# First stage of a two-layer graph kernel: linear maps with features on partitions, Sigmoid as one instruction, W applied first in round two, splits and norm by groups of tiles

## The chip, the cores and the metric

The kernel runs on one core of a Trainium2 chip. The metric is the time on the device of one execution, in microseconds (us). Several executions are timed, and their median counts. One further execution is recorded by the hardware profiler, and every duration below is from that record.

## The reference, cut to what matters

N = 2708 nodes have D = 128 features each, and `adj` is a 2708 x 2708 matrix of zeros and ones. The change touches layer 0 alone:

```python
neigh1 = adj @ x
x1 = swish(neigh1 @ W + b)
neigh2 = adj @ x1
x2 = swish(neigh2 @ W + b)
x = layernorm(x + x2)
```

Here `swish(z) = z * sigmoid(z)`. Layer 1 is attention over all nodes with 128 heads of width 8, and takes the rest of the time. It is the same before and after.

## The kernel before, in words

The program is a row of blocks. Each block gives every engine its own list of instructions, and all engines meet at a barrier before the next one. `layer0` is the first stage and the subject here; `project` makes the queries, keys and values; `weigh` and `attend` are the attention, in a loop over heads; `finish` ends the program. No scheduler stands between this text and the engines: an engine runs its list in the order written, and the waits on semaphores are written out.

The nodes lie in T = 22 tiles of 128 rows (the last has 20). The columns of `adj` are cut into 6 chunks of CH = 452, each of which fills most of one of the 8 banks of the matmul memory `ps`.

Stage one goes like this. SyncE (SP) loads W, b, and x in one transfer for 21 tiles and a small one for the last (L130 to L134). GpSimd (POOL) writes zeros to `ident`, makes the identity matrix of it with `affine_select` (L145), and then issues four transfers for each tile of `adjT`, which turn float32 into bf16 on the way (L156, L157; the second half of the matrix lies in the tile `weight`, where later stages put other data, so the profile shows that name for it and for all scratch). To keep float32 accuracy with bf16 matmuls, x is split into three bf16 parts: ScalarE (ACT) casts all 22 tiles at once (L212), VectorE (DVE) subtracts (L244), ACT casts the remainder (L214), DVE subtracts again (L249). `aggregate` then runs 22 tiles x 3 parts x 6 chunks = 396 matmuls (L166) on TensorE (PE), which leave the sum with features on partitions. ACT copies three chunks of it to `nT` and DVE the other three (L218, L253).

`linear` (L178, L180) applies W by groups of four tiles: for each tile one narrow float32 matmul with a piece of `nT` as the weights, and a second one with one row that adds b. This puts nodes on partitions again. For each group DVE clamps (L260), ACT takes an exponential (L221), DVE adds one (L262), takes a reciprocal (L263) and multiplies (L264). A second round does the same with x1: split, aggregate, copy, linear, swish. Then, over all 22 tiles at a time, DVE adds x (L266), takes `bn_stats` (L268) and `bn_aggr` (L271), adds EPS (L273); ACT takes the root (L223), DVE the reciprocal (L275) and the normed tiles (L277). SP stores them as y1 (L137, L138) once all are normed. PE turns them (L202) and DVE copies them to `yT` (L281). The block ends for SP when y1 has landed.

The lines that fix the order around the change are the body of PE's list:

```python
aggregate(pe, True)
...
linear(pe, 0)
pe.wait_ge(split_act, 4)
pe.wait_ge(split_vec, 4)
aggregate(pe, False)
linear(pe, 1)
```

## Time and profile before

| | us |
|---|---|
| median of 3 runs (7486.58 to 7492.3) | 7489.78 |
| the profiled execution, its own time | 7491.24 |
| its span in the trace | 7489.4 |
| stage one, to the issue of the next stage's first load | 288.21 |

Times in the trace count from the start of the span. A row of the timeline gives the start, the duration, engine, line, operation, what is written and read, how many instructions are merged in the row, and in brackets how long the engine stood idle before and what ended that. A row of the table by stretches gives the stretch and its length, then busy time and number of instructions of PE, of PE's weight loads, DVE, ACT and POOL, then the granted clock of TensorE (1.00 is 2.4 GHz, 0.50 is 1.2 GHz), the busy share of the DMA engines and the GB/s that they moved. A row of the groups by line gives count, busy us and mean ns of one, then the idle time before them. One float32 matmul of the program is two records in the trace; a bf16 one is one.

### The profile page before, as it was taken

What the parts mean: (1) busy time and instruction counts of PE and PEld (TensorE: products, weight loads), DVE (VectorE), ACT (ScalarE), POOL (GpSimd) and SP (SyncE); (2) the same over time, 40 slices, a digit from 0 to 9 for tenths busy, and PEclk for the clock granted to TensorE, in tenths of its full rate; (3) what the DMA queues carried; (4) which work ended last, traced back from release to release, by engine and by line L of the source; (5) the groups of instructions that cost most, each with busy time, mean ns of one, the idle gap of its engine ahead of it and who ended that gap; (6) DMA issues with size and microseconds to landing.
All of it is one profiled execution on the core that took longest, in us unless ns stands there. A gap on an engine that the chain in (4) does not pass through costs nothing. (4 is left out here: it accounts for less than half of the span.)

```text
span 7489.4 us, 182433 instructions
## 1 busy us (share of the span) xinstructions
PE 6426.3 (86%) x63774; PEld 2032.6 (27%) x63774; DVE 6368.1 (85%) x6314; ACT 6969.4 (93%) x5801; POOL 6130.0 (82%) x2958
## 2 busy tenths in 40 slices
PE   7658888888888888888888888888888888888886
PEld 4322222222222222222222222222222222222224
DVE  2658888888888888888888888888888888888886
ACT  0249999999999999999999999999999999999994
POOL 2138888888888888888888888888888888888883
PEclk8779999999999999999999999999999999999998
DMA  4251111111111111111111111111111111111113
GB/s 87 82 182 28 23 27 23 27 23 27 24 27 23 27 24 27 25 25 27 23 27 23 27 23 27 23 27 23 27 24 27 23 27 24 27 26 24 27 24 95
DMA packets 559251, 253.69 MB, mean 34 GB/s; under 512 B 403989, under 2 KB 515506, under 8 KB 558214
## 3 DMA queue, kind: packets, MB, share of 16 engines
q1 hardware_dynamic: 546054, 227.07, 14.8%
q0 software_dynamic: 12288, 14.67, 1.1%
q8 instruction: 550, 9.01, 0.5%
q14 instruction: 359, 2.94, 0.1%
HBM read 195.10 MB, written 61.10 MB: 34 GB/s over the span
## 5 line engine op out<-in xcount | busy, mean ns | idle before, releaser
L671 POOL TENSOR_TENSOR prob<-prob,weight 128x904 f32<-128x904 f32 x2816 | 5982.5, 2124 | 835.8 <-ACT prob L725 835.8
L703 DVE SCALAR_TENSOR_TENSOR prob<-adj_a,scores 128x904 f32<-128x904 bf16 x5632 | 5918.0, 1093 | 761.9 <-PE scores L753 751.0
L728 ACT ACTIVATE prob<-prob 128x1808 f32<-128x1808 f32 x2816 | 5912.1, 2099 | 1.8 <-DVE prob L703 1.7
L770 PE MATMUL sums<-prob,v_aug 128*9 128x339 f32 x45088 | 3744.2, 449 | 3.8 <-POOL prob L671 1.7
L725 ACT ACTIVATE prob<-scores 128x904 f32<-128x904 f32 x2816 | 3690.0, 1310 | 24.4 <-PE scores L753 24.4
L753 PE MATMUL scores<-q_st,k_st 50*128 50x452 bf16 x16896 | 2634.4, 359 | 816.9 <-ACT prob L725 787.9
L753 PEld LDWEIGHTS scores<-q_st,k_st 50*128 50x128 bf16 x16896 | 809.4, 93 | 3485.8 <-ACT prob L725 1653.7
L770 PEld LDWEIGHTS sums<-prob,v_aug 128*9 128x9 f32 x45088 | 961.7, 89 | 1557.6 <-issue 1553.9
L473 POOL TENSOR_TENSOR parts<-weight,parts 128x1024 bf16<-128x1024 f32 (+1 forms) x44 | 93.7, 2131 | 354.1 <-DVE parts L453 347.4
L166 PE MATMUL ps<-adj_a,part 128*128 128x452 bf16 x528 | 147.8, 362 | 38.4 <-DVE part L249 38.4
L218 ACT COPY yT<-ps 128x452 f32<-128x452 f32 x6 | 2.8, 543 | 163.7 <-PE ps L166 163.7
L694 DVE COPY o_sb<-sums 128x339 f32<-128x339 f32 x257 | 131.3, 511 | 26.4 <-PE sums L770 5.5
L253 DVE COPY yT<-ps 128x452 f32<-128x452 f32 (+1 forms) x6 | 3.4, 621 | 157.3 <-PE ps L166 157.3
L420 ACT ACTIVATE parts<-ps 128x1024 bf16<-128x1024 f32 (+1 forms) x44 | 45.5, 1034 | 78.7 <-DMA k_d<-parts 50.9
L445 DVE SCALAR_TENSOR_TENSOR weight<-ps,parts 128x1024 f32<-128x1024 f32 (+1 forms) x44 | 53.6, 1219 | 56.7 <-ACT weight L423 47.7
L1019 ACT COPY zT<-ps 128x1024 f32<-128x1024 f32 (+1 forms) x22 | 21.6, 980 | 79.2 <-PE ps L991 79.2
L166 PE MATMUL ps<-weight,part 128*128 128x452 bf16 x264 | 94.9, 360 | 0.0
L389 PE MATMUL ps<-wk,yT 128*128 128x512 f32 (+1 forms) x88 | 55.0, 760 | 43.2 <-DVE weight L445 37.7
L166 PEld LDWEIGHTS ps<-adj_a,part 128*128 128x128 bf16 x528 | 51.5, 98 | 90.8 <-issue 42.7
L428 ACT COPY weight<-ps 128x1024 f32<-128x1024 f32 (+1 forms) x22 | 22.4, 1020 | 53.2 <-DMA v_d<-weight 53.2
L221 ACT ACTIVATE weight<-weight 128x512 f32<-128x512 f32 (+1 forms) x12 | 7.1, 594 | 62.4 <-DVE weight L260 62.4
L389 PE MATMUL ps<-wv,yT 128*128 128x512 f32 (+1 forms) x88 | 49.6, 692 | 15.9 <-ACT weight L428 15.9
(93 smaller groups left out, 863.4 us busy)
## 6 DMA issues: line engine op xcount, KB each, us to landing
k_st<-k_d SPq DMA_DIRECT2D x256, 126.9 KB
q_st<-q_d SPq DMA_DIRECT2D x1280, 21.2 KB
q_st<-q_d SPq DMA_DIRECT2D x1280, 21.1 KB
k_st<-k_d SPq DMA_DIRECT2D x256, 84.6 KB
k_d<-parts SPq DMA_DIRECT2D x10, 1536.0 KB
q_d<-parts SPq DMA_DIRECT2D x10, 1536.0 KB
o_d<-o_sb SPq DMA_DIRECT2D x903, 11.9 KB
z<-o_d SPq DMA_DIRECT2D x21, 576.0 KB, 5.5
```

The source lines that it names most:

```text
L166: last = nc.tensor.matmul(ps[:, c, 0:CH], part[k][:, t, :], chunk(keep, c // 3, t, c % 3), start=(t == 0 and k == 0), stop=(t == T - 1 and ...
L389: last = nc.tensor.matmul(ps[0:rows(t), bank + j, :], lhs, w[c][:, 512 * j:512 * (j + 1)], start=True, stop=True)
L420: nc.scalar.activation(buffer(i)[:, 0:8], by_row(bank(i)), ACT.Copy, scale=sc).then_inc(high, 1)
L445: nc.vector.scalar_tensor_tensor(out=by_row(rem[0:r, i % 2]), in0=by_row(bank(i)), scalar=sc, in1=buffer(i)[:, 0:8], op0=ALU.mult, op1=ALU ...
L473: nc.gpsimd.tensor_tensor(buffer(i)[:, 16:24], by_row(rem[0:rows(t), i % 2]), buffer(i)[:, 8:16], ALU.subtract).then_inc(low, 1)
L671: nc.gpsimd.tensor_tensor(p, p, weight[:, half, pair].rearrange("p (j n) -> p j n", n=CH), ALU.mult).then_inc(weighed, 1)
L694: nc.vector.tensor_copy(o_sb[:], O[:, half, 0:QT]).then_inc(o_copied, 1)
L703: nc.vector.scalar_tensor_tensor(out=prob[:, buffer(s), :, cols], in0=adj_a[:, half, pair, :, cols], scalar=ADJ_GAIN, in1=S[:, 2 * u:2 * u ...
L725: nc.scalar.activation(prob[:, buffer(s), :, 2 * CH:], S[:, 4:6, 0:CH], ACT.Exp).then_inc(exps, 1)
L728: nc.scalar.activation(p, p, ACT.Exp).then_inc(exps, 1)
L753: last = nc.tensor.matmul(S[:, 2 * u + j, 0:CH], k_st[band, par, 128 * t:128 * (t + 1)], q_st[band, half, cols], start=True, stop=True)
L770: last = nc.tensor.matmul(O[32 * g:32 * g + H + 1, half, 0:QT], v_aug[:, par, t, :], prob[:, buffer(s), j, g * QT:(g + 1) * QT], start=(t ...
```

## The change

Only `layer0` changes. SP loads x in six groups of up to four tiles, ahead of W and b, and b as one value on each partition. POOL issues the adjacency first and makes `ident` after it. The splits go by groups: ACT's `top` and `middle` and DVE's `remainder` and `bottom` take four tiles each, and PE waits for the parts of one group at a time.

After the first sum the linear map keeps features on partitions: six matmuls of 452 columns with W as the weights (`lin`). ACT takes Sigmoid with b as bias (`gates`), and DVE computes (z + b) times the gate in one instruction a chunk (`swish`). In round two W comes first: `forward` multiplies each tile of x1 by W, which puts nodes on partitions, the split reads that from the matmul memory, and the second sum is then already the linear map's result. The `forward` of four of the six groups stands between the parts of the second sum. After it come `gates` and `swish` once more, `flip` turns the result tile by tile, and the residual and the norm go by groups: `moments` and `scales` on DVE, the root, the normed tiles (Identity with scale and bias) and the copies to `yT` on ACT.

```diff
-        x1 = keep["spare"][:, 0:T * D].rearrange("p (t d) -> p t d", d=D)
+        xT = keep["spare"][:, 0:T * D]
+        rem = keep["spare"][:, T * D:2 * T * D].rearrange("p (t d) -> p t d", d=D)
+        gate = keep["spare"][:, 2 * T * D:2 * T * D + NP]
...
-        b_sb = sb("b_sb", [1, D])
-        ones_row = sb("ones_row", [1, 128])
-        tmp = keep["spare"][:, T * D:(T + 4) * D].rearrange("p (t d) -> p t d", d=D)
+        b_col = sb("b_col", [D, 1])
...
+        shift = sb("shift", [128, T])
...
         @block.sync
         def _(sp):
+            for i, (g, n) in enumerate(GROUPS):
+                full = min(g + n, FULL)
+                sp.dma_start(xs[:, g:full], tiled(x)[:, g:full]).then_inc(x_in[i], 16)
+                if full < g + n:
+                    sp.wait_ge(pads, 1)
+                    sp.dma_start(xs[0:REST, FULL], x[FULL * 128:N]).then_inc(x_in[i], 16)
             sp.dma_start(w_sb[:], W).then_inc(w_in, 16)
-            sp.dma_start(b_sb[:], b.rearrange("(a d) -> a d", a=1)).then_inc(w_in, 16)
-            sp.dma_start(xs[:, 0:FULL], tiled(x)).then_inc(x_in, 16)
-            sp.wait_ge(pads, 1)
-            sp.dma_start(xs[0:REST, FULL], x[FULL * 128:N]).then_inc(x_in, 16)
+            sp.dma_start(b_col[:], b.rearrange("(d a) -> d a", a=1)).then_inc(w_in, 16)
...
         @block.gpsimd
         def _(pool):
-            nc.gpsimd.memset(ident[:], 0.0).then_inc(id_made, 1)
-            pool.wait_ge(id_made, 1)
-            nc.gpsimd.affine_select(out=ident[:], in_=ident[:], compare_op=ALU.not_equal, fill=1.0, base=0,
-                                    pattern=[[-1, 128]], channel_multiplier=1).then_inc(id_made, 1)
-
...
-                    pool.wait_ge(pads, 2)
+                    pool.wait_ge(pads, 4)
...
+            nc.gpsimd.memset(ident[:], 0.0).then_inc(id_made, 1)
+            pool.wait_ge(id_made, 1)
+            nc.gpsimd.affine_select(out=ident[:], in_=ident[:], compare_op=ALU.not_equal, fill=1.0, base=0,
+                                    pattern=[[-1, 128]], channel_multiplier=1).then_inc(id_made, 1)
 
         @block.tensor
         def _(pe):
-            pe.wait_ge(split_act, 2)
-            pe.wait_ge(split_vec, 2)
-            aggregate(pe, True)
-            linear(pe, 0)
-            pe.wait_ge(split_act, 4)
-            pe.wait_ge(split_vec, 4)
-            aggregate(pe, False)
-            linear(pe, 1)
-            pe.wait_ge(id_made, 2)
-            for i, (g, n) in enumerate(GROUPS):
+            def aggregate(rnd, t0, n):
+                for t in range(t0, t0 + n):
+                    if rnd == 0:
+                        pe.wait_ge(adj_in[t], 64)
+                    for k in range(3):
+                        for c in range(6):
+                            last = nc.tensor.matmul(ps[:, c, 0:CH], part[k][:, t, :], chunk(keep, c // 3, t, c % 3),
+                                                    start=(t == 0 and k == 0), stop=(t == T - 1 and k == 2))
+                return last
+
+            def forward(i):
+
+                g, n = GROUPS[i]
+                if i >= 2:
+                    pe.wait_ge(high, NG + i - 1)
+                    pe.wait_ge(rest, NG + i - 1)
+                for j in range(n):
+                    end = min(128 * (g + j + 1), N)
+                    pe.wait_ge(swished, -(-end // CH))
+                    last = nc.tensor.matmul(ps[:, 6 + i % 2, j * D:(j + 1) * D], xT[:, 128 * (g + j):128 * (g + j + 1)],
+                                            w_sb[:], start=True, stop=True)
+                last.then_inc(projected, 1)
+
...
+                    pe.wait_ge(swished, 6 - (-end // CH))
+                    last = nc.tensor.transpose(ps[:, 6 + i % 2, j * D:(j + 1) * D], xT[:, 128 * (g + j):128 * (g + j + 1)],
+                                               ident[:])
+                last.then_inc(flipped, 1)
...
+            pe.wait_ge(pads, 5)
+            for i, (g, n) in enumerate(GROUPS):
+                pe.wait_ge(low, i + 1)
+                last = aggregate(0, g, n)
+            last.then_inc(summed, 1)
+            pe.wait_ge(w_in, 32)
+            for c in range(6):
+                if c < 3:
+                    pe.wait_ge(copied_a, c + 1)
+                else:
+                    pe.wait_ge(copied_v, c - 2)
+                nc.tensor.matmul(ps[:, c, 0:width(c)], w_sb[:], nT[:, c * CH:c * CH + width(c)], start=True, stop=True)\
+                  .then_inc(lin, 1)
+            forward(0)
+            forward(1)
+            pe.wait_ge(swished, 6)
+            for i, (g, n) in enumerate(GROUPS):
+                pe.wait_ge(low, NG + i + 1)
+                last = aggregate(1, g, n)
+                if i + 2 < NG:
+                    forward(i + 2)
+            last.then_inc(summed, 1)
+            pe.wait_ge(id_made, 2)
+            flip(0)
+            flip(1)
+            for i in range(2, NG):
+                flip(i)
+                turn(i - 2)
+            turn(NG - 2)
+            turn(NG - 1)
 
...
+            def top(rnd, i):
+                src = group(xs, i) if rnd == 0 else bank(i)
+                nc.scalar.copy(group(part[0], i), src).then_inc(high, 1)
+
+            def middle(rnd, i):
+                act.wait_ge(rest, rnd * NG + i + 1)
+                nc.scalar.copy(group(part[1], i), group(rem, i)).then_inc(mid, 1)
+
+            def gates(rnd):
+                for c in range(6):
+                    if rnd == 0:
+                        act.wait_ge(lin, c + 1)
+                    nc.scalar.activation(gate[:, c * CH:c * CH + width(c)], ps[:, c, 0:width(c)], ACT.Sigmoid,
+                                         bias=b_col[:]).then_inc(gated, 1)
+
...
+                for t in range(g, g + n):
+                    nc.scalar.activation(xs[:, t], xs[:, t], ACT.Identity, scale=rstd[:, t:t + 1],
+                                         bias=shift[:, t:t + 1]).then_inc(normed, 1)
...
+            for i in range(NG):
+                act.wait_ge(x_in[i], 16 if i < NG - 1 else 32)
+                top(0, i)
+                if i:
+                    middle(0, i - 1)
+            middle(0, NG - 1)
...
+            gates(0)
+            for i in range(NG):
+                act.wait_ge(projected, i + 1)
+                top(1, i)
+                middle(1, i)
+            act.wait_ge(summed, 2)
+            act.wait_ge(swished, 6)
+            gates(1)
+            for i in range(NG + 2):
+                if i < NG:
+                    g, n = GROUPS[i]
+                    act.wait_ge(varred, i + 1)
+                    nc.scalar.activation(rstd[:, g:g + n], rstd[:, g:g + n], ACT.Sqrt).then_inc(rooted, 1)
+                if 1 <= i <= NG:
+                    norm(i - 1)
+                if i >= 2:
+                    place(i - 2)
...
+            def remainder(rnd, i):
+                src = group(xs, i) if rnd == 0 else bank(i)
+                dve.wait_ge(high, rnd * NG + i + 1)
+                nc.vector.tensor_tensor(group(rem, i), src, group(part[0], i), ALU.subtract).then_inc(rest, 1)
...
+            def swish(rnd):
+                for c in range(6):
+                    dve.wait_ge(gated, 6 * rnd + c + 1)
+                    nc.vector.scalar_tensor_tensor(
+                        out=xT[:, c * CH:c * CH + width(c)], in0=ps[:, c, 0:width(c)], scalar=b_col[:],
+                        in1=gate[:, c * CH:c * CH + width(c)], op0=ALU.add, op1=ALU.mult).then_inc(swished, 1)
+
+            def moments(i):
+                g, n = GROUPS[i]
+                dve.wait_ge(flipped, i + 1)
+                nc.vector.tensor_tensor(group(xs, i), group(xs, i), bank(i), ALU.add).then_inc(joined, 1)
...
+            def scales(i):
+                g, n = GROUPS[i]
+                dve.wait_ge(rooted, i + 1)
+                nc.vector.reciprocal(rstd[:, g:g + n], rstd[:, g:g + n]).then_inc(shifted, 1)
+                dve.wait_ge(shifted, i + 1)
+                nc.vector.scalar_tensor_tensor(out=shift[:, g:g + n], in0=mv[:, g:g + n, 0], scalar=-1.0,
+                                               in1=rstd[:, g:g + n], op0=ALU.mult, op1=ALU.mult).then_inc(scaled, 1)
...
+            nc.vector.memset(xT[:, N:], 0.0).then_inc(pads, 1)
+            for i in range(NG):
+                remainder(0, i)
+                if i:
+                    bottom(0, i - 1)
+            bottom(0, NG - 1)
+            dve.wait_ge(summed, 1)
+            for c in range(3, 6):
+                nc.vector.tensor_copy(nT[:, c * CH:c * CH + width(c)], ps[:, c, 0:width(c)]).then_inc(copied_v, 1)
+            swish(0)
+            for i in range(NG):
+                remainder(1, i)
+                bottom(1, i)
+            swish(1)
+            for i in range(NG):
+                moments(i)
+                if i:
+                    scales(i - 1)
+            scales(NG - 1)
```

Three places show how the instructions stand now. On PE, between the two sums, this is the end of the linear map before (L178 reads `yT` and W, L180 adds b) and the start of the second sum (L166):

```order
L180 MATMUL ps<-b_sb,ones_row 128x128
L178 MATMUL ps<-w_sb,yT 128x128 [waits swished]
L180 MATMUL ps<-b_sb,ones_row 128x128
L178 MATMUL ps<-w_sb,yT 128x128
L180 MATMUL ps<-b_sb,ones_row 128x128
L166 MATMUL ps<-adj_a,part 128x452 [waits split_vec,split_act]
```

There are 44 such narrow matmuls a round, and the second sum stands behind them and behind two waits for the whole split. In the changed kernel the same place reads (L190 is the sum, L240 `lin`, L203 `forward`, `weight` there is `xT`):

```order
L190 MATMUL ps<-weight,part 128x452
L240 MATMUL ps<-yT,w_sb 128x452 [waits copied_a,w_in]
L240 MATMUL ps<-yT,w_sb 128x452 [waits copied_a] x2
L240 MATMUL ps<-yT,w_sb 128x452 [waits copied_v] x2
L240 MATMUL ps<-yT,w_sb 128x448 [waits copied_v]
L203 MATMUL ps<-w_sb,weight 128x128 [waits swished] x8
L190 MATMUL ps<-adj_a,part 128x452 [waits low0,swished]
```

Six wide matmuls and eight narrow ones stand there now, and the wait is for one group's parts. On POOL, at the start of the program, the list was:

```order
L143 MEMSET ident 128x128
L145 ISA [waits id_made]
L145 AFFINE_SELECT ident<-ident 128x128
L156 DMA adj_a<-in_adjT_dram 128x904
L157 DMA weight<-in_adjT_dram 128x452
```

and is now, at the end of the 88 transfers (L175, L176):

```order
L175 DMA adj_a<-in_adjT_dram 20x904
L176 DMA weight<-in_adjT_dram 20x448
L177 MEMSET ident 128x128
L179 ISA [waits id_made]
L179 AFFINE_SELECT ident<-ident 128x128
```

The identity and the instruction ahead of it (ISA) moved from ahead of all transfers to behind them. On ACT, at the end of the first sum, the changed list has a table load that the list before lacks:

```order
L297 COPY yT<-ps 128x452 [waits summed]
L297 COPY yT<-ps 128x452 x2
L274 ACT_TABLE_LOAD [waits lin]
L274 ACTIVATE weight<-ps,b_col 128x452 [waits w_in]
L274 ACTIVATE weight<-ps,b_col 128x452 [waits lin] x4
```

It stands behind the wait for the first of the six wide matmuls.

## Rows read from the trace of the kernel before

**Rows 1.** Busy time by stretches: first sum, between the sums, second sum, tail.
```profile
20.27:98.62 78.35, 78.34 (x396) 38.88 (x396) 0.00 (x0) 0.00 (x0) 35.62 (x68) 1.00 0.95 166
98.62:149.33 50.71, 29.93 (x89) 20.49 (x89) 36.59 (x29) 10.05 (x11) 0.00 (x0) 0.55 0.00 0
149.33:227.99 78.66, 78.66 (x396) 38.97 (x396) 0.00 (x0) 0.00 (x0) 0.00 (x0) 0.97 0.00 1
227.99:288.20 60.21, 35.05 (x111) 24.14 (x110) 49.22 (x102) 6.48 (x11) 0.00 (x0) 0.54 0.08 23
```

**Rows 2.** Timeline of POOL, the start and one later place.
```profile
8.78 0.28 POOL L145 TENSOR_SCALAR_AFFINE_SELECT ident<-ident 128x128 f32<-128x128 f32 x1 [7.83 <-issue]
9.04 0.86 POOL L156 DMA_DIRECT2D adj_a<-in_adjT_dram  x1
...
410.69 0.86 POOL L477 PARTITION_ALL_REDUCE kall<-kall  x1 [5.71 <-issue]
```

**Rows 3.** DMA, GB/s in 40 equal slices: of 0 to 20 us, then of 60 to 90 us.
```profile
GB/s 0 0 0 52 80 0 16 66 184 348 401 385 381 377 385 228 2 0 0 0 0 72 94 210 181 185 145 164 182 199 207 183 186 201 199 191 197 202 193 213
...
GB/s 204 206 207 201 204 217 196 207 207 200 211 203 204 204 209 202 204 203 206 211 196 212 202 207 202 205 206 205 205 200 184 71 12 0 22 0 0 0 0 0
```

**Rows 4.** Timeline of DVE between the sums: one group's swish.
```profile
110.33 0.69 DVE L260 TENSOR_SCALAR weight<-ps 128x512 f32<-128x512 f32 x1
...
112.18 3.35 DVE L263 RECIPROCAL weight<-weight 128x512 f32<-128x512 f32 x1
...
116.32 0.69 DVE L260 TENSOR_SCALAR weight<-ps 128x512 f32<-128x512 f32 x1
```

**Rows 5.** Timeline of ACT and DVE at the end of the first sum.
```profile
98.66 1.41 ACT L218 COPY yT<-ps 128x452 f32<-128x452 f32 x3 [81.68 <-PE ps L166]
...
98.66 1.70 DVE L253 COPY yT<-ps 128x452 f32<-128x452 f32 x3 [78.48 <-PE ps L166]
```

**Rows 6.** Table by stretches: second sum slow and fast, clock's fall, wide float32.
```profile
149.33:154.56 5.23, 5.23 (x15) 2.05 (x16) 0.00 (x0) 0.00 (x0) 0.00 (x0) 0.50 0.01 3
154.89:227.99 73.10, 73.10 (x382) 36.77 (x380) 0.00 (x0) 0.00 (x0) 0.00 (x0) 1.00 0.00 1
...
103.00:104.00 1.00, 1.00 (x6) 0.73 (x4) 0.00 (x0) 0.00 (x0) 0.00 (x0) 0.81 0.00 0
...
298.69:300.80 2.11, 2.10 (x4) 1.16 (x4) 2.11 (x2) 0.44 (x1) 0.00 (x0) 1.00 0.00 0
```

**Rows 7.** Timeline of PE after the first sum: narrow float32 matmuls at 2.4 GHz.
```profile
101.45 0.49 PE L178 MATMUL ps<-w_sb,yT 128*128 128x128 f32 x2
...
102.28 0.49 PE L178 MATMUL ps<-w_sb,yT 128*128 128x128 f32 x2
```

**Rows 8.** Groups of ACT by line and shape, whole span.
```profile
L432 ACT ACTIVATE weight<-weight,kall 128x2816 f32<-128x2816 f32 x1 | 2.6, 2637 | 0.0
...
L221 ACT ACTIVATE weight<-weight 128x512 f32<-128x512 f32 x10 | 6.3, 629 | 52.3 <-DVE weight L260 52.3
L212 ACT CAST part<-xs 128x2816 bf16<-128x2816 f32 x1 | 2.5, 2538 | 6.6 <-DMA xs<-in_x_dram 6.6
```

**Rows 9.** Timeline of ACT, the second table load.
```profile
263.53 0.42 ACT L221 ACTIVATE weight<-weight 128x256 f32<-128x256 f32 x1 [5.06 <-DVE weight L260]
263.96 1.28 ACT L223 ACT_TABLE_LOAD   x1
```

**Rows 10.** Timeline of DVE in the tail: statistics of 22 tiles, reciprocal.
```profile
269.67 4.35 DVE L268 BATCH_NORM_STATS2 stats<-xs 128x6 f32<-128x128 f32 x22
274.06 1.56 DVE L271 BATCH_NORM_AGGREGATE mv<-stats 128x2 f32<-128x6 f32 x22
...
276.12 0.29 DVE L275 RECIPROCAL rstd<-rstd 128x22 f32<-128x22 f32 x1 [0.29 <-ACT rstd L223]
```

**Rows 11.** Timeline of SP's queue: the store of y1, the next stage's first load.
```profile
282.21 0.41 SPq L137 DMA_DIRECT2D y_d<-xs  x1
...
288.21 0.36 SPq L356 DMA_DIRECT2D wk<-in_wk_dram  x1
```

More of the change, by code:

```diff
@@ L157, in _ @@
                     pool.dma_start(adj_b[0:r, half, t // 2, t % 2, 0:n1 - n2], adjT[at, n2:n1]).then_inc(adj_in[t], 16)
-        def aggregate(pe, first):
-            for t in range(T):
-                if first:
-                    pe.wait_ge(adj_in[t], 64)
-                for k in range(3):
-                    for c in range(6):
-                        last = nc.tensor.matmul(ps[:, c, 0:CH], part[k][:, t, :], chunk(keep, c // 3, t, c % 3),
-                                                start=(t == 0 and k == 0), stop=(t == T - 1 and k == 2))
-            last.then_inc(summed, 1)
@@ new lines, in flip @@
+            def flip(i):
+                g, n = GROUPS[i]
+                if i >= 2:
+                    pe.wait_ge(joined, i - 1)
+                for j in range(n):
+                    end = min(128 * (g + j + 1), N)
+                    pe.wait_ge(swished, 6 - (-end // CH))
+                    last = nc.tensor.transpose(ps[:, 6 + i % 2, j * D:(j + 1) * D], xT[:, 128 * (g + j):128 * (g + j + 1)],
+                                               ident[:])
+                last.then_inc(flipped, 1)
@@ new lines, in _ @@
+            for i in range(NG):
[4 more added lines that the diff above has]
+            middle(0, NG - 1)
+            act.wait_ge(summed, 1)
+            for c in range(3):
+                nc.scalar.copy(nT[:, c * CH:(c + 1) * CH], ps[:, c, 0:CH]).then_inc(copied_a, 1)
+            act.wait_ge(w_in, 32)
+            gates(0)
[3 more added lines that the diff above has]
+                middle(1, i)
@@ L266, in _ @@
-            link(nc.vector.tensor_tensor(xs[:], xs[:], x1, ALU.add))
-            for t in range(T):
-                last = nc.vector.bn_stats(stats[:, t], xs[:, t])
-            link(last)
-            for t in range(T):
-                last = nc.vector.bn_aggr(mv[:, t], stats[:, t])
-            link(last)
-            nc.vector.tensor_scalar(rstd[:], mv[:, :, 1], EPS, None, ALU.add).then_inc(varred, 1)
-            dve.wait_ge(rooted, 1)
-            link(nc.vector.reciprocal(rstd[:], rstd[:]))
```

132 lines of the change are left out of this document (51 added, 81 removed).

## The prediction, made before the changed kernel was run

> **What bounds the kernel now.** Only stage one changes, so I first cut the span into stretches and asked in each what PE waits for. The table by stretches [rows 1] shows four: the first sum of 78.35 us and the second of 78.66 us, in which PE is busy from end to end and no other compute engine is on the path; 50.71 us between them, in which DVE is busy for 36.59 us and PE for 29.93 us; and a tail of 60.21 us, in which DVE is busy for 49.22 us. Ahead of the first sum lie 20.27 us. Together 288.20 us of the 7489.4 us span. What follows stage one is the same code and starts from the same barrier, so I take it as unchanged.
>
> The timelines then say why. At the start POOL's select waits 7.83 us for nothing that the profile shows, and the first adjacency transfer is issued behind it, at 9.04 us [rows 2]. The DMA slices show x alone, at up to 401 GB/s until some 8 us, and adjacency data from 10.5 us on, at about 200 GB/s, until some 83.5 us [rows 3]. Between the sums one group of four tiles takes 116.32 - 110.33 = 5.99 us on DVE, 3.35 us of it a reciprocal [rows 4]. In the tail everything from the statistics on runs over 22 tiles at a time, and y1 is issued last [rows 10, 11].
>
> **Start: -10.8 us.** Moving the identity behind the transfers lets POOL issue the first before 8.78 - 7.83 = 0.95 us [rows 2], say at 0.75 us, if the 7.83 us belong to the select. In favour: the all-reduce, another operation of its own kind, has an idle 5.71 us of the same sort ahead of it [rows 2]. A tile of adjacency is 128 x 2708 bf16 values, 0.69 MB, and x is 1.4 MB. Adding up the half-microsecond slices from 10.5 us, 0.69 MB are there at about 14.9 us, 5.9 us after the first issue [rows 2, 3]; by that tile 0 would be there at 6.65 us. But x now loads at the same time, which no row shows. Its 1.4 MB at about 385 GB/s are 3.6 us of all engines [rows 3]. The bounds: adjacency is not held up (6.65 us, then PE waits for the split instead), or wholly by x (10.2 us). I take 9.5 us, nearer to the upper end, since x is first in the queue.
>
> The rule of the Trainium skill here (DMA: Bandwidth & Descriptors, Queues, rings and completion order) is that each engine takes turns between queues. By an equal share tile 0 would come at about 9 us, and the sum would be half a microsecond lower; no row here has both queues busy at once.
>
> The split of group 0 needs x of groups 0 and 1, since ACT takes the second cast ahead of the first remainder. At half rate 0.5 MB are there some 3 us after the first data at 1.6 us [rows 3], at 4.5 us; then two casts on ACT of 0.63 us [rows 8] and one 0.69 us subtraction on DVE [rows 4], about 2.2 us with hand-overs: 6.8 us. So tile 0 decides, at 9.5 instead of 20.27 us. Thereafter PE takes 18 matmuls of 73.10 / 382 = 0.1914 us [rows 6], 3.44 us a tile, and the transfers 0.69 MB / 205 GB/s = 3.4 us: PE is just the slower. The first sum keeps its 78.35 us.
>
> **Between the sums: -39.3 us.** The copies are as before: PE can start once ACT's first chunk is out, about 0.55 us (three took 1.41 us) [rows 5], plus 0.3 us of hand-over, 0.85 us. Six wide matmuls: four records of 512 columns took 2.11 us [rows 6], two records are one matmul, so 452 columns cost 1.055 x 452 / 512 = 0.93 us, six 5.6 us: 6.45 us. Gates (about 0.65 us on ACT by L221 [rows 8]; an operand read from memory adds 0.1 us, 2637 against 2538 ns for the same number of elements [rows 8]) and swish (0.57 us by the copies [rows 5] to 0.69 us [rows 4]; I take 0.6) run a chunk behind and are hidden. Group 0 of `forward` needs chunks 0 and 1 only: four narrow matmuls of (102.28 - 101.45) / 2 = 0.415 us [rows 7], 1.7 us: 8.1 us. The split of group 0 is then 2 x 0.63 + 2 x 0.69 us and five hand-overs of 0.06 us (estimate), 2.95 us, and 0.3 us to PE: 11.4 us instead of 50.7. It could be 10.5 us if hand-overs cost nothing, and 16.6 us if the wide and narrow matmuls ran at 1.2 GHz.
>
> The new Sigmoid load stands on ACT behind the first wide matmul. A load took 1.28 us and began the moment the instruction before it ended, 263.53 + 0.42 = 263.95 against 263.96 us [rows 9]. It delays the first gate to about 3.1 us, while the last wide matmul ends at 6.45 us: hidden, cost nothing; without that cover it would cost 1.3 us.
>
> The Trainium skill (ScalarE: Activation LUTs, What ACT_TABLE_LOAD costs) speaks against adding a set of functions: it counts 2.66 us for each switch, with a drain. By it the sum would still be the same if hidden and at most 2.7 us higher; the row has 1.28 us and no gap ahead of it.
>
> **Second sum: +4.2 us.** 396 x 0.1914 = 75.8 us stay. New in the same queue are 14 narrow matmuls of `forward`, 5.8 us, with nothing on PE beside them; their splits have a whole group's sum, 13.8 us, to hide in. The slow beginning is 5.23 us for 14 whole matmuls at clock 0.50 [rows 6], 2.55 us more than at 2.4 GHz. Whether it comes back is open: before, the clock fell at about 103.6 us, after narrow matmuls alone since the sum's end at 98.62 us [rows 1, 6, 7]; in the changed kernel narrow ones and a pause fill the time from 6.45 to 11.4 us, about as long. I take half, 1.3 us. 82.9 us instead of 78.66; between 81.6 and 84.7.
>
> **Tail: -32.2 us.** Gate 0 is done 0.7 us after the sum, six swishes follow at 0.6 us: 4.4 us; the flips run beside them. A group of four on DVE: residual 0.69 us [rows 4], statistics 4 x 4.35 / 22 = 0.79, aggregates 4 x 1.56 / 22 = 0.28 [rows 10], one small operation under 0.29 us, say 0.18, starts and waits 0.25: 2.2 us. `scales` is two small ones, 0.45 us. Five groups of four and one of two: 5 x 2.2 + 1.45 = 12.45 us, and four `scales` ahead of the last `moments`, 1.8 us: 18.65 us. ACT needs per group a root (0.2), four Identities of 128 columns (0.36 each, an estimate from 2538 ns / 2816 elements plus 0.15 and two reads of 0.1 us [rows 8]) and a copy (0.63): 2.5 us with waits, so it keeps pace just behind DVE's 2.65 us. Behind the last `moments` come `scales` 4, `norm` 4 and a copy, and `norm` 5 of two tiles: 0.45 + 1.5 + 0.65 + 0.75 = 3.35 us: 22.0 us. The store of y1 was issued at 282.21 and the next stage began at 288.21 us, 6.0 us later [rows 11]; it still waits for all tiles, and the last copies to `yT` (1.5 us) hide in it. 28.0 us instead of 60.2; between 26 us (DVE with less waiting) and 31 us (ACT slower).
>
> **Sum.** -10.8 - 39.3 + 4.2 - 32.2 = -78.1 us. The profiled execution took 7491.24 us, 1.5 us above the median, so it would take 7413 us, and the median 7412 us.
>
> **Rivals.**
> 1. The 7.83 us are POOL's own start and stay ahead of its first transfer. Against: the memsets ahead run at once, and the 5.71 us later in the program. PE would start at about 15 us: 5.5 us less gain, 7417 us. Chance 0.08.
> 2. In the tail ACT and DVE take turns instead of overlapping, since each group goes DVE, ACT, DVE, ACT, PE, ACT and ACT's list is in order. For it: those waits are all new. Against: the lists have DVE one group ahead. Five groups then cost ACT's 2.5 us more: +12.5, 7424 us. Chance 0.10.
> 3. Slower: the clock. Broken up by narrow float32 matmuls, PE is granted 1.2 GHz through both sums, as it was between the sums while it was busy with narrow ones (0.55 on average) [rows 1, 6]. A sum at 5.23 / 14 = 0.37 us a matmul costs 396 x (0.37 - 0.19) = 72 us more; it decides from 1.1 sums at that level on. Both: +144 - 3, about 7555 us. Against: a break is 1.7 us, and narrow matmuls still ran at 2.4 GHz at 102.28 us [rows 7]. Chance 0.015.
> 4. The stage ends earlier but the rest ends when it did, because a later stage has its own time from the start or the regrouping does not overlap as written. Nothing in the trace paces the loop from outside. 7490 us, chance 0.015.
>
> The forecast has 0.79. From its bounds (7407 to 7424 us), the spread of the runs (3 us each way) and rivals 1 and 2, the range is 7402 to 7430 us. A measurement of this kernel tells 0.2%, 15 us, from no change; so faster 0.97 (forecast, rivals 1 and 2), same 0.015, slower 0.015.
>
> **What would show it.** POOL's first transfer before 1 us and PE's first matmul at 9 to 10 us; six wide matmuls between the sums within 6 us at clock 1.00; the second sum within 12 us of the first; 1.7 us breaks in it; y1 issued some 22 us behind it and the next stage's first load at about 210 us. A first matmul at 15 us is rival 1; DVE idle for over 2 us in each group of the tail is rival 2; a long stretch of a sum at clock 0.50 is rival 3. I am wrong altogether if the next stage starts early and the end is not earlier by the same amount.

## The result, and the profile after

The changed kernel takes **7410.56 us** (median of four runs, 7409.09 to 7413.21), the kernel before in the same rounds 7489.55 us (7486.58 to 7492.3). The ratio is 0.9896, with a 95% interval of 0.9884 to 0.9908: faster by 1.04%, or 79 us. The forecast was 7412 us, 78 us less. The profiled execution of the changed kernel took 7409.28 us, its span is 7407.4.

The table by stretches, cut at the same four events as [rows 1] (columns as there; PEclk is the last but two):

```profile
11.47:90.07 78.60, 78.47 (x396) 38.46 (x396) 5.23 (x9) 4.45 (x9) 36.98 (x72) 1.00 1.04 182
90.07:99.62 9.55, 6.57 (x29) 4.17 (x29) 6.79 (x12) 7.66 (x13) 0.00 (x0) 1.00 0.00 0
99.62:178.71 79.09, 79.09 (x424) 41.65 (x424) 6.15 (x10) 5.00 (x9) 0.00 (x0) 1.00 0.00 1
178.71:207.25 28.54, 10.20 (x45) 7.08 (x44) 16.69 (x74) 17.38 (x41) 0.00 (x0) 0.64 0.17 50
```

| stretch | before, us | after, us | change | forecast |
|---|---|---|---|---|
| start | 20.27 | 11.47 | -8.8 | -10.8 |
| first sum | 78.35 | 78.60 | +0.3 | 0 |
| between the sums | 50.71 | 9.55 | -41.2 | -39.3 |
| second sum | 78.66 | 79.09 | +0.4 | +4.2 |
| tail | 60.21 | 28.54 | -31.7 | -32.2 |
| stage one | 288.20 | 207.25 | -81.0 | -78.1 |
| all that follows | 7201.2 | 7200.2 | -1.0 | 0 |

The timeline of POOL answers to [rows 2]. Its first transfer is issued at 1.28 us, and the idle time of the select has moved with it, to 55.74 us, behind the transfers:

```profile
1.28 0.86 POOL L175 DMA_DIRECT2D adj_a<-in_adjT_dram  x1 [0.83 <-POOLq L1226]
...
55.74 0.28 POOL L179 TENSOR_SCALAR_AFFINE_SELECT ident<-ident 128x128 f32<-128x128 f32 x1 [7.57 <-issue]
```

The timeline of PE between the sums shows twelve records, which are six wide matmuls, and sixteen, which are eight narrow ones, then one pause for the split of group 0.

```profile
90.79 4.78 PE L240 MATMUL ps<-yT,w_sb 128*128 128x452 f32 x12 [0.72 <-ACT yT L297]
95.41 1.95 PE L203 MATMUL ps<-w_sb,weight 128*128 128x128 f32 x16
99.62 0.55 PE L190 MATMUL ps<-adj_a,part 128*128 128x452 bf16 x2 [2.27 <-DVE part L326]
```

ACT's timeline shows the table load under the first wide matmuls and six gates behind it; DVE's shows six swishes, one chunk behind the gates:

```profile
91.87 1.28 ACT L274 ACT_TABLE_LOAD   x1 [0.35 <-PE ps L240]
93.17 3.27 ACT L274 ACTIVATE weight<-ps,b_col 128x452 f32<-128x452 f32 x6
```
```profile
93.84 3.66 DVE L331 SCALAR_TENSOR_TENSOR weight<-ps,b_col,weight 128x452 f32<-128x452 f32 x6 [2.03 <-ACT weight L274]
97.42 0.68 DVE L322 TENSOR_TENSOR weight<-ps,part 128x512 f32<-128x512 f32 x1
```

SP's list ends the stage, as in [rows 11], 81 us earlier, and it takes 5.96 us from y1's store to the next load, where it took 6.00:

```profile
201.29 0.38 SPq L161 DMA_DIRECT2D y_d<-xs  x1
...
207.25 0.35 SPq L455 DMA_DIRECT2D wk<-in_wk_dram  x1
```

So the size came out because the large terms did. How closely it did is in part luck. A start that was 2.0 us worse than forecast met a stretch between the sums that was 1.9 us better. The stage gained 2.9 us more than forecast, since the second sum was 3.8 us shorter than expected. And the two profiled executions differ by 82 us, the medians by 79: some 3 us is what executions of one kernel differ by. The experiments ask whether each part gains for the reason given.

### The profile page after: what moved, and what is told of

Its sections match the earlier page's. It is cut to its first block and busy times, and to the rows that moved or that the text cites. A ratio compares the mean times of both kernels' runs of the same rounds, so it can differ in the third digit from the quotient of the medians.

```text
span 7407.4 us, 182261 instructions
## 1 busy us (share of the span) xinstructions
PE 6379.0 (86%) x63676; PEld 2003.2 (27%) x63676; DVE 6313.0 (85%) x6287; ACT 6982.0 (94%) x5852; POOL 6128.7 (83%) x2958
## 5 line engine op out<-in xcount | busy, mean ns | idle before, releaser
L190 PE MATMUL ps<-adj_a,part 128*128 128x452 bf16 x528 | 145.6, 357 | 13.9 <-DMA weight<-in_adjT_dram 11.5
L1118 ACT COPY zT<-ps 128x1024 f32<-128x1024 f32 (+1 forms) x22 | 21.5, 979 | 81.6 <-PE ps L1090 81.6
L190 PE MATMUL ps<-weight,part 128*128 128x452 bf16 x264 | 93.8, 355 | 0.0
L190 PEld LDWEIGHTS ps<-adj_a,part 128*128 128x128 bf16 x528 | 50.6, 97 | 64.9 <-issue 16.2
L1090 PE MATMUL ps<-ident,z 128*128 128x128 f32 (+1 forms) x176 | 24.6, 288 | 38.3 <-DVE z L1138 38.3
```

The source lines that it names most:

```text
L190: last = nc.tensor.matmul(ps[:, c, 0:CH], part[k][:, t, :], chunk(keep, c // 3, t, c % 3), start=(t == 0 and k == 0), stop=(t == T - 1 and ...
```

## The experiments

"Stage end" is the first load of the next stage, 207.25 us in the changed kernel. Experiments 1 to 8 are one execution each.

### 1. The identity ahead of the transfers again

```diff
         def _(pool):
+            nc.gpsimd.memset(ident[:], 0.0).then_inc(id_made, 1)
+            pool.wait_ge(id_made, 1)
+            nc.gpsimd.affine_select(out=ident[:], in_=ident[:], ...
             for t in range(T):
```

> The changed kernel with one part undone: POOL makes the identity ahead of the adjacency transfers again. Theory (the wait of 7.8 us belongs to the select): the first transfer is issued at 9.0 us again, x has the DMA engines to itself and has landed by 8 us, and tile 0 comes 5.9 us after the issue, so PE's first matmul is at about 15 us instead of 11.47 us and the kernel takes 3.5 us more, about 7414 us. Rival (the wait is POOL's own start or the transfers' own): the first transfer stays near 1.3 us after the wait wherever it stands, PE starts near 11.5 us, 7410.5 us.

Measured: 7418.11 us, stage end 212.19, 4.94 us later. POOL and PE, first rows of each:

```profile
9.45 0.80 POOL L169 TENSOR_SCALAR_AFFINE_SELECT ident<-ident 128x128 f32<-128x128 f32 x1 [8.50 <-issue]
10.22 0.86 POOL L179 DMA_DIRECT2D adj_a<-in_adjT_dram  x1
```
```profile
17.35 0.91 PE L190 MATMUL ps<-adj_a,part 128*128 128x452 bf16 x2 [17.35 <-DMA weight<-in_adjT_dram]
```

The wait belongs to the select, wherever it stands: 7.83 us in [rows 2], 7.57 behind the transfers, 8.50 here. The Trainium skill (GPSIMD Engine Reference, Instruction dispatch) has a cost of this kind, some 6 us with no instruction in the profile, at the first call of a newly loaded GpSimd routine; the rows agree in kind and are 1.6 to 2.5 us longer.

The run also sizes what the forecast had to guess. Here the adjacency meets almost no x any more (the DMA slices hold at most 65 GB/s from 8 us on and nothing from 8.6 us until the first issue), and tile 0 takes 17.35 - 10.22 = 7.13 us alone. The expectation had taken 5.9 us for it and an earlier first issue, so its 15 us and 7414 us came out too low; that the select holds the wait stands.

### 2. Most of x behind tile 0

```diff
             for i, (g, n) in enumerate(GROUPS):
+                if i == 2:
+                    sp.wait_ge(adj_in[0], 64)
```

> The changed kernel, but SP issues groups 2 to 5 of x only when tile 0 of the adjacency has landed. In the changed kernel tile 0 landed 10.2 us after its first issue, before it took 5.9 us. Theory (it shares the engines with x): with 0.5 MB of x ahead instead of 1.4 MB, tile 0 lands about 5.9 + 1.4 us after 1.28 us, PE's first matmul is at about 8.6 us instead of 11.47 and the kernel takes 2.9 us less, 7407.5 us. Rival (the adjacency is slow to start for a reason of its own): PE starts at 11.5 us, no change.

Measured: 7412.5 us; PE begins at 9.41, 2.06 us earlier, but the stage ends at 207.02, only 0.23 us earlier, and the time is not the 7407.5 us expected. The first sum now ends at 89.31, so it is 79.9 us long and not 78.6; PE's timeline shows two waits for later tiles of the adjacency, while the held-back x is still on its way (ACT gets its last group at 27.33 us):

```profile
21.66 0.56 PE L192 MATMUL ps<-adj_a,part 128*128 128x452 bf16 x2 [0.36 <-DMA weight<-in_adjT_dram]
...
26.27 0.55 PE L192 MATMUL ps<-adj_a,part 128*128 128x452 bf16 x2 [0.98 <-DMA weight<-in_adjT_dram]
```

x and the adjacency share the DMA engines: tile 0 took 7.13 us alone and 11.47 - 1.28 = 10.19 us beside x. So x that is put off is most likely paid for later, in these 1.34 us of waits. Of the 0.76 us that are left at the end of the first sum the tail loses 0.53 us; it lasted 28.54 us in one profile of the changed kernel and 29.07 in the other (experiment 10), so that is spread.

### 3. Before's narrow matmuls without the one-row matmul that adds b

```diff
-                    nc.tensor.matmul(ps[...], nT[...], w_sb[:], start=True, stop=False)
-                    last = nc.tensor.matmul(ps[...], ones_row[:], b_sb[:],
-                                            start=False, stop=True)
+                    last = nc.tensor.matmul(ps[...], nT[...], w_sb[:], start=True, stop=True)
```

> The kernel before without the second matmul of each pair in its linear maps, the one-row matmul that adds b: layer 0 is computed without b. Theory A (the narrow float32 matmuls took 0.415 us there and 0.244 us in the changed kernel because the one-row matmul stands between them): the 22 that are left go at about 0.24 us each at 2.4 GHz, a group's linear map ends after 1 us instead of 3.3 us. Theory B (the price is that of the narrow shape itself or of its operands): they stay at 0.415 us, a group takes 1.7 us. By both DVE's 5.97 us a group still set the length between the sums: 50.7 us less 2.3 us by A, less 1.6 us by B; likewise in the tail; about 7485 us by A, 7486.5 us by B.

Measured: **7546.63 us**, 57 us slower than before and not 3 to 5 us faster, although the stage ends at 283.61, 4.6 us earlier. On the disputed point the timelines of PE are plain. Before, a one-row matmul stands between the narrow ones of [rows 7]:

```profile
101.86 0.48 PE L180 MATMUL ps<-b_sb,ones_row 1*128 1x128 f32 x2
```

Here they follow each other:

```profile
101.11 2.02 PE L178 MATMUL ps<-w_sb,yT 128*128 128x128 f32 x16 [1.99 <-DVE yT L251]
```

Sixteen records, eight matmuls, take 2.02 us, 0.25 us each, where [rows 7] had a narrow one and its one-row partner every 0.83 us. The changed kernel issues no one-row matmul, so its narrow ones cost 1.95 / 8 = 0.244 us.

The 60 us come later, in the attention loop. PE's waits between 560 and 7240 us (engine, line, releaser: us in total, times, longest) have a row that before lacks and that the changed kernel has for one wait of 2.9 us, and the page counts 569 packets on the first queue of instructions where both others have 550:

```profile
PE scores L751 <- issue: 59.2, 20, 3.2
```
```profile
878.81 1.33 PE L768 MATMUL sums<-prob,v_aug 128*9 128x339 f32 x16
883.28 1.31 PE L751 MATMUL scores<-q_st,k_st 50*128 50x452 bf16 x6 [3.14 <-issue]
```
```profile
q8 instruction: 569, 9.32, 0.5%
```

Twenty times, at the ends of the passes of the loop (the second time at 1206.47 us, 323 us after the first), PE stands some 3 us for nothing that the profile shows. The loop's code had not been touched, only the list ahead of it.

The changed kernel meets such a wait once, after the last pass:

```profile
7174.79 0.75 PE L852 MATMUL scores<-q_st,k_st 50*128 50x452 bf16 x6 [2.95 <-issue]
```

Every version of it in these experiments has it once too, at 2.67 to 3.22 us; before has none. So the change costs some 3 us there, which the row "all that follows" holds.

### 4. The same, with each narrow matmul issued twice

```diff
+                    nc.tensor.matmul(ps[...], nT[...], w_sb[:], start=True, stop=True)
                     last = nc.tensor.matmul(ps[...], nT[...], w_sb[:], start=True, stop=True)
```

> The kernel before without the one-row bias matmuls (layer 0's linear maps are without b), as in the earlier run whose attend loop became 60 us longer, but with each narrow matmul issued twice, so that TensorE's list has as many instructions ahead of the loop as before's, and the second one is of the same shape as the first. In that earlier run TensorE stood 20 times for 2.96 us on nothing that the profile shows, once in each pass of the loop (59.2 us), and 19 more packets of instructions were moved. Theory (the stall belongs to where the loop's instructions lie in TensorE's list, through the fetch of code at the loop's back edge): with the list at its old length the 20 stalls are gone, 550 packets of instructions as before, the rest of the program takes 7201 to 7204 us as in before; the narrow matmuls still take about 0.25 us each, and the stage ends 0 to 4 us earlier than before's 288.2: span 7486 to 7490, time about 7489. Rival (the loop is slowed by something else that goes with leaving the one-row matmuls out, the clock or the data): the stalls stay, rest about 7261, time 7543 to 7548.

Measured: 7483.7 us, some 5 us under the expected 7489: the row of 20 stalls is gone, the queue of instructions has 550 packets again, but from the stage's end at 284.63 on the program takes 7197.3 us, 4 less than the least expected. Two of these matmuls, both of full height, follow each other every 0.22 us:

```profile
101.11 0.39 PE L178 MATMUL ps<-w_sb,yT 128*128 128x128 f32 x2
101.33 0.39 PE L180 MATMUL ps<-w_sb,yT 128*128 128x128 f32 x2
101.56 0.39 PE L178 MATMUL ps<-w_sb,yT 128*128 128x128 f32 x2
```

Both points are settled as far as a restored list can settle them: the stalls came when 88 matmuls were missing from the list and went when 88 others stood there, and 0.415 us is the spacing when full and one-row matmuls alternate. That the stall is a fetch of code is the likeliest reading of the 19 extra packets; no row ties a packet to a stall.

### 5. The whole split ahead of the second sum

```diff
             pe.wait_ge(swished, 6)
-            for i, (g, n) in enumerate(GROUPS):
-                pe.wait_ge(low, NG + i + 1)
-                last = aggregate(1, g, n)
-                if i + 2 < NG:
-                    forward(i + 2)
+            for i in range(2, NG):
+                forward(i)
+            pe.wait_ge(low, 2 * NG)
+            last = aggregate(1, 0, T)
```

> The changed kernel with one part undone: in round two all six groups are multiplied by W and split before the second sum starts, so the sum is in one piece. Theory: the splits follow each other at 2.16 us a group (ACT's two casts and the waits between them), the last one ends some 10 us later than group 0 did, so the second sum starts about 20 us after the first instead of 9.55 us; 3.4 us of narrow matmuls leave the sum; PE stands idle for some 8 us ahead of it, and its first 5 us run at 1.2 GHz again as in the kernel before, 2.55 us: in all about 9.5 us more, 7420 us. Rival (the clock does not fall in such a pause): 7417.5 us. Rival (groups in round two hide nothing, the chain of one split is what counts): 7410 us.

Measured: 7422.32 us, stage end 216.09, 8.84 us later. PE waits 3.64 us for the last group, and then runs at 1.2 GHz, a granted clock of 0.50 (table by stretches):

```profile
108.11 0.94 PE L190 MATMUL ps<-adj_a,part 128*128 128x452 bf16 x2 [3.64 <-DVE part L325]
```
```profile
108.50:113.50 5.00, 5.00 (x15) 2.08 (x14) 0.00 (x0) 0.00 (x0) 0.00 (x0) 0.50 0.01 3
```

The second sum starts at 108.11 and not at 99.62, 9.05 us longer after the first. The sum no longer holds the 14 narrow matmuls of 0.244 us, 3.4 us less, but its first 15 matmuls take until 113.73, 5.62 us where 15 x 0.1914 = 2.87 us would do at 2.4 GHz. The grouping is worth 8.84 us at the stage's end, of which this slow beginning is 2.75.

### 6. The reciprocal back, six chunks kept

```diff
+                    nc.vector.tensor_scalar(gate, ps, b_col[:], -80.0, ALU.add, ALU.max)
...
-                    nc.scalar.activation(gate, ps, ACT.Sigmoid, bias=b_col[:])
+                    nc.scalar.activation(e, e, ACT.Exp, scale=-1.0)
...
+                    nc.vector.tensor_scalar(e, e, 1.0, None, ALU.add)
+                    nc.vector.reciprocal(e, e)
```

> The changed kernel with its gate made again as before's was, but still by six chunks: VectorE clamps, ScalarE takes Exp, VectorE adds one, takes the reciprocal and multiplies, in place of the one Sigmoid instruction and one VectorE instruction. Theory (the reciprocal's length was the bulk of the stretch between the sums and a third of the tail): VectorE's chain becomes the bound, with one reciprocal of 128x452 at 3.35 and some 0.6 to 0.7 us for what goes with it, about 4.0 us a chunk and 24 us for six. Between the sums: 9.55 becomes about 32.5 us, since the splits can't begin before the last chunk; the tail grows by as much less what ran beside it, some 20 to 23 us. Span about 7407 + 45 = 7452, time about 7455 us. Rival (most of what the change gained there came from the layout and from W going first, the gate's steps lie beside other work): both stretches within 5 us of the changed kernel's, time 7410 to 7418.

Measured: 7467.57 us, stage end 255.29, 48.0 us later. The profile is 58.3 us longer; of the other 10 us 6.3 lie in the attention loop, more than two profiles of one program differ by (below). The trace places 4.06 of them: one wait of DVE for nothing that the profile shows, which no other profile has, 15.7 us after PE's one stall behind the loop's last pass. DVE's list ahead of the loop is longer in this run; the cause was not tried, and the rest is open.

```profile
7243.77 3.11 DVE L817 SCALAR_TENSOR_TENSOR prob<-adj_a,scores 128x904 f32<-128x904 bf16 x3 [4.06 <-issue]
```

The table by stretches, between the sums, second sum, tail:

```profile
90.12:122.66 32.54, 9.30 (x29) 5.86 (x29) 31.02 (x30) 6.58 (x12) 0.00 (x0) 0.62 0.00 0
...
122.66:203.16 80.50, 80.50 (x424) 42.05 (x424) 6.16 (x10) 5.01 (x9) 0.00 (x0) 0.98 0.00 1
203.16:255.29 52.13, 11.31 (x45) 7.61 (x44) 40.49 (x92) 17.52 (x41) 0.00 (x0) 0.57 0.09 27
```

+23.0 between the sums, as expected, +23.6 in the tail and +1.4 in the second sum. One chunk on DVE:

```profile
100.30 0.39 DVE L341 TENSOR_SCALAR weight<-weight 128x452 f32<-128x452 f32 x1
100.72 2.98 DVE L343 RECIPROCAL weight<-weight 128x452 f32<-128x452 f32 x1
103.73 0.69 DVE L345 SCALAR_TENSOR_TENSOR weight<-ps,b_col,weight 128x452 f32<-128x452 f32 x1
```

This is 4.04 us a chunk against 0.61. In the new order of work the Sigmoid is worth 48.0 us, more than half of the whole change.

### 7. The normalization on DVE

```diff
-                    nc.scalar.activation(xs[:, t], xs[:, t], ACT.Identity, scale=rstd[:, t:t + 1],
-                                         bias=shift[:, t:t + 1]).then_inc(normed, 1)
...
+                    nc.vector.tensor_scalar(xs[:, t], xs[:, t], mv[:, t, 0:1], rstd[:, t:t + 1],
+                                            ALU.subtract, ALU.mult).then_inc(normed, 1)
```

> The changed kernel with the normalization itself moved from ScalarE (Identity with scale and bias, 0.41 each at the tail's end) to VectorE (one tensor-scalar instruction a tile, with mean and reciprocal deviation). Theory (in the tail the two engines keep pace with each other and VectorE's statistics set it; work moved to VectorE is added to its chain): VectorE spends about 1.0 to 1.4 us more on each group of four, ScalarE's backlog of four Identities (1.65) at the end goes away; y1 is issued 0 to 2 us later than 201.3, time 7410 to 7413. Rival (ScalarE alone is the last bound of the tail, VectorE waits for it): y1 is issued about 1.6 to 2 us earlier, at 199.4, time about 7408.5.

Measured: 7413.19 us; y1 is issued at 201.88, 0.59 us later. As the theory had it: DVE ends 2.98 us later (201.85 instead of 198.87), although its three waits, 1.93 us in all, are gone; what ACT had left behind DVE's end, 2.4 us, goes in return. DVE and SP, this run:

```profile
201.25 0.60 DVE L347 TENSOR_SCALAR xs<-xs,mv,rstd 128x128 f32<-128x128 f32 x2
```
```profile
201.88 0.38 SPq L161 DMA_DIRECT2D y_d<-xs  x1
```

### 8. y1 stored by group

```diff
-            sp.wait_ge(normed, T)
-            sp.dma_start(tiled(y1), xs[:, 0:FULL]).then_inc(y_out, 16)
+            for i, (g, n) in enumerate(GROUPS):
+                sp.wait_ge(normed, g + n)
+                full = min(g + n, FULL)
+                sp.dma_start(tiled(y1)[:, g:full], xs[:, g:full]).then_inc(y_out, 16)
```

> The changed kernel with y1 stored group by group, each as soon as it is normalized, in place of one store of all of y1 after the last. Theory (of the 6 us between the issue of y1 and the next stage's first load, about half is the transfer of 1.4 MB, the rest what any transfer takes to land and be seen): the last store is issued at the same 201.3 but holds only 128 KB or less, the next stage's load comes about 3 us after it, at 204.4 in place of 207.25; time about 7407.5. Rival (the 6 us don't depend on the size of the last store): 207.2, no change, 7410.5.

Measured: the stage ends at 204.33, 2.92 us earlier, and the next load comes 1.74 us after the issue of the last, small store, instead of 5.54 us:

```profile
202.59 0.37 SPq L164 DMA_DIRECT2D y_d<-xs  x1
204.33 0.35 SPq L457 DMA_DIRECT2D wk<-in_wk_dram  x1
```

The time, 7411.47, shows none of it: this run's attention loop (first `scores` matmul to the end of the last `sums`) took 6806.5 us, 3.7 more than in the profile of the changed kernel. One run can't tell 3 us here, so the next two were taken in five rounds.

### 9 and 10. Stores by group with flips further ahead, beside the changed kernel

```diff
             flip(0)
             flip(1)
-            for i in range(2, NG):
+            flip(2)
+            for i in range(3, NG):
                 flip(i)
-                turn(i - 2)
+                turn(i - 3)
+            turn(NG - 3)
```

> The changed kernel with y1 stored group by group (the run with that alone had the next stage's first load 2.92 us earlier, 204.33 in place of 207.25, but its own time, 7411.47, was no shorter, since its attend loop took 6806.5 in place of 6802.8 us) and with each flip of the tail issued one group further ahead of the turn, so that VectorE needn't wait 1.35 us for it at the fourth group. Theory (what ends the first stage earlier arrives at the end; the loop and the stage after it vary by some 3 us from run to run): the first load of the next stage comes at about 203, VectorE has no gap over 0.3 us in its tail, and the median over five rounds is 7406 to 7408, against 7410.5 of the changed kernel in the same rounds. Rival (the next stage takes back what it is given, since the last small store and its own loads meet): stage one ends at 203, the time is 7410 to 7412 as the changed kernel's.

> The changed kernel itself, beside the version with the stores by group, on the same chip and in the same rounds, for the spread of its parts from run to run. Theory (the differences of 3 to 9 us in the attend loop between runs of kernels whose loop is the same are spread, not effects of the edits): median 7409 to 7413 as before, the first stage again ends at 207.2 within 0.3 us, the loop takes 6802 to 6807 us, at or above the 6802.8 of its first profile. Rival (each build's loop has a length of its own): the loop takes 6802.8 again within 0.5 us.

Measured: the version takes **7409.62 us** (four runs, 7406.54 to 7412.39), the changed kernel beside it 7415.3 (7412.81 to 7417.12): 5.7 us, and no run of the one reaches into the other's. Against the kernel before the ratios are 0.9896 (0.9879 to 0.9913) and 0.9902 (0.9885 to 0.9918). Expected were 7406 to 7408 and 7410.5, so both came out longer, and their difference a little larger. The version's stage ends at 200.93, earlier than the expected 203: PE happened to begin at 10.27, and the tail lasts 23.3 us instead of 28.5, with DVE's wait at the fourth group gone. How much of the tail's gain is the flips' own was not taken apart. In the changed kernel a turn that waits for ACT stands ahead of that flip in PE's list, and DVE stands behind it (rows of PE and of DVE, changed kernel):

```profile
189.33 1.12 PE L226 MATMUL ps<-ident,xs 128*128 128x128 f32 x4 [4.48 <-ACT xs L281]
190.24 1.06 PE L215 MATMUL ps<-ident,weight 128*128 128x128 f32 x4
```
```profile
191.33 0.69 DVE L338 TENSOR_TENSOR xs<-xs,ps 128x512 f32<-128x512 f32 x1 [1.35 <-PE ps L215]
```

The changed kernel's own second profile missed the expectation in one way that matters: its stage ended at 209.29, not at 207.2. 1.7 us of that are the second sum, which here fell to half clock for a part of its first 5 us, 0.67 on average (table by stretches; the same stretch of the first profile has 1.00):

```profile
100.30:105.50 5.20, 5.20 (x20) 2.24 (x19) 0.69 (x1) 0.26 (x1) 0.00 (x0) 0.67 0.00 0
```

And its loop took 6806.1 us, against 6802.8 the first time, for the same program. So a few us in the loop are spread, and the rival, that each build's loop has a length of its own, falls; the 56 us more of experiment 3 are not spread.

## Why the prediction was right, step by step

**Start, -8.8 forecast -10.8: mis-sized, and past its own upper bound** (11.47 us, where "wholly by x" was put at 10.2). The mechanism held, rival 1 fell (first transfer at 1.28 us, and experiment 1). The failing step is the 5.9 us from the first issue until 0.69 MB are there, taken as the time until tile 0 is there. Alone the tile takes 7.13 us (experiment 1). There, too, 0.69 MB have been moved 5.8 us after the issue, but when PE begins 0.94 MB have, so that at least 0.25 MB of later tiles have been moved by then; why, no row shows. Also the first issue is at 1.28, not 0.75. From 1.28 + 7.13 = 8.41 us, sharing with x adds 3.06 us; the forecast took 9.5 - 6.65 = 2.85 for it. By equal turns between queues, the rule of the Trainium skill (DMA: Bandwidth & Descriptors, Queues, rings and completion order) that the prediction weighed, it would have been about 2.4, an estimate. Nor does x go wholly first: it has the engines until about 4 us (0.52 MB), but from then until PE begins the adjacency's queue (q0) moves more than x's (q1), and the last three groups of x come after tile 0 (ACT gets them at 15.35, 19.62 and 20.93 us). DMA queues from 4 to 11.47 us, with packets, MB and share of 16 engines:

```profile
q0 software_dynamic: 717, 0.90, 76.1%
q1 hardware_dynamic: 929, 0.46, 28.0%
```

Experiment 2 shows that starting earlier still would gain little: 2.06 us won at the start were 0.76 at the end of the first sum.

**Between the sums, -41.2 forecast -39.3: right, each matmul overpriced.** Six wide ones took 95.41 - 90.79 = 4.62 us instead of 5.6: 0.77 each and not the 0.93 taken from a stretch of 2.11 us in [rows 6]. That is two matmuls alone, from the first's start to the second's end. Where they follow each other in before, at clock 1.00 and with DVE just as busy (all of 475.70 to 482.57 us), four records come every 1.72 us, 0.86 a matmul of 512 columns and 0.76 for 452; the price could have been read there:

```profile
477.42 1.88 PE L389 MATMUL ps<-wv,yT 128*128 128x512 f32 x4
479.13 1.88 PE L389 MATMUL ps<-wq,yT 128*128 128x512 f32 x4
480.85 1.88 PE L389 MATMUL ps<-wv,yT 128*128 128x512 f32 x4
```

The narrow ones took 0.244 and not 0.415 us: [rows 7] shows a narrow matmul that alternates with a one-row one, and the prediction read the spacing as the narrow one's own price (experiments 3 and 4). The table load's 1.28 us were hidden under the wide matmuls but for some 0.3 (an estimate): the swishes run back to back from the first gate on, and the split's first subtraction, behind them on DVE at 97.42 us, starts 0.34 us after the cast that it needs (96.50 + 0.58 us). Experiment 6 shows that the Sigmoid carries 23.0 us of this stretch.

**Second sum, +0.4 forecast +4.2: two terms mis-sized.** The 14 narrow matmuls cost 14 x 0.244 = 3.4 us instead of 5.8. The slow beginning, taken at half, was absent in this execution, 2.55 us less than before; in the second profile of the same kernel the sum took 80.8 us, with the clock down again. Of the seven profiles that have this split and this gate (this one and experiments 1, 2, 7, 8, 9 and 10) that one alone has it, so half was too high a price. Without the grouping it came in the one profile taken (experiment 5). The stated upper bound, 84.7 us, does not follow from its terms: 81.6 + 2.55 is 84.2.

**Tail, -31.7 forecast -32.2: right**, y1 22.6 us behind the sum (forecast 22.0) and the next load 5.96 us later (6.0). Here, too, small errors nearly cancel. DVE's six groups, from 183.00 to 197.90 us, take 14.90 us where 14.25 were forecast: the work alone is 13.30, and on top come waits of 1.35 and 0.25 us on flips, which were not in the sum. What follows them took 3.39 us (forecast 3.35): ACT's Identities take 0.41 us and not 0.36, `scales` less. Three quarters of the gain are the Sigmoid's 23.6 us; experiment 7 shows ACT and DVE in balance. What grouping the statistics gains by itself was not tried. Experiments 1, 5 and 6, each undoing one part, come to 4.9 + 8.8 + 48.0 = 61.8 us of the stage's 81.0; the other 19 us, of the wide matmuls, W first and the grouped norm, were not taken apart.

**The rivals.** 2 (engines take turns): DVE has one wait over a microsecond in the tail, not one a group. 3 (1.2 GHz through both sums): PEclk is 1.00 in both; where the clock fell in other profiles, it was in the first 5 us of the second sum (experiments 5, 6 and 10). 4 (the gain doesn't arrive): all that follows took 7200.2 us against 7201.2. Yet the argument against rival 4, that nothing paces the loop from outside, was too simple: experiment 3 lost 60 us in a loop whose code it did not touch. That risk, of either sign, stood in no case of the prediction, and the change happened to meet it once, for 2.95 us, and not twenty times.

## What to carry to other kernels

Price an operation from rows in which it follows its own kind: the spacing in an alternating pair (0.415 us) was not the price of its full matmul (0.24). A DVE reciprocal over a large tile (2.98 us for 452 columns) on the path between two TensorE stretches can be worth more than the reordering around it, when ScalarE has the whole function in one instruction: here 48 us, against 9 for the grouped split and 5 for the identity. After any change ahead of a hardware loop, look at the loop too: compare its waits named "issue" and the packets on the instruction queues, since here a shorter list was a slower program.

## What the runs showed of the hardware that was not expected

- TensorE stalled 2.96 us in each of 20 passes of an unchanged loop (59.2 us) when 88 matmuls were left out of the list ahead of it, with 19 more packets of instructions; with 88 put back, none. The changed kernel has one such stall, of 2.95 us, after the last pass.
- Alternating full and one-row narrow float32 matmuls follow each other every 0.415 us at 2.4 GHz, the full ones among themselves 0.22 to 0.25.
- In the same program the second sum ran at full clock in one profile and had 0.67 for its first 5 us in another, behind the same pause of 2.27 us.
